# Routing weights of the expert layers by match_replace and a subtraction; both halves of the transposed norm copied by VectorE

**Profile.** How to read it: one execution, slowest core, us unless ns; L and a number is a source line. 1 busy time by engine, 2 the same in 40 slices (tenths; PEclk the granted TensorE clock), 3 DMA queues, 4 the chain that set the end, 5 groups by cost and what they waited for, 6 DMA issues and landing times.

```text
span 637.5 us, 11698 instructions; the slowest of 8 cores (627.3 to 637.5 us)
## 1 busy us (share of the span) xinstructions
PE 584.8 (92%) x4343; PEld 318.8 (50%) x4343; DVE 424.4 (67%) x729; ACT 392.5 (62%) x695; POOL 262.0 (41%) x253
## 2 busy tenths in 40 slices
PE   5987999999999799999999999678999999998896
PEld 2664545464575344444444454334555555555442
DVE  1366555141214449898998998968899999997541
ACT  4145342752543465877877778431899999998631
POOL 2000010000060004545454455463799998999400
PEclk9999997999999999999999999969999999999999
DMA  8962460019930312544535543682344444449002
GB/s 225 277 166 73 116 150 0 2 32 242 226 68 15 117 49 73 178 160 150 200 135 177 184 145 136 168 236 81 105 124 110 124 113 119 123 104 349 19 15 88
DMA packets 51337, 82.51 MB, mean 129 GB/s; under 512 B 6046, under 2 KB 38207, under 8 KB 51282
## 3 DMA queue, kind: packets, MB, share of 16 engines
q1 hardware_dynamic: 51282, 81.77, 44.3%
HBM read 62.98 MB, written 18.49 MB: 128 GB/s over the span
## 4 chain that ended last, share of the span: by engine, by line
PE 61%; issue 18%; DVE 11%; DMA 5%; POOL 3%; ACT 2%; SPq 0%; POOLq 0%; ACTq 0%; DVEq 0%
PE banks L1381 24%; PE banks L1730 11%; PE banks L1764 6%; DVE x_largest L1886 3%; PE banks L1391 3%; PE banks L1775 2%; PE banks L628 2%; DMA w_down<-in_f_w_down 2%; PE banks L623 2%; PE banks L77 2%; DMA k_parts<-k_part 2%; DVE x_r8T L1900 2%; PE banks L637 2%; PE banks L342 1%; POOL x_feature L1149 1%
## 5 line engine op out<-in xcount | busy, mean ns | idle before, releaser
L1381 PE MATMUL banks<-k_wkv,k_ctx 128*125 128x512 f32 x384 | 170.4, 593 | 1.3 <-ACT banks L1444 1.3
L1844 ACT ACTIVATE x_steps<-banks,x_bias,q_pair_scale 112x1000 uint16<-112x1000 f32 x96 | 113.7, 1184 | 29.6 <-PE banks L1730 25.4
L1886 DVE TENSOR_REDUCE x_largest<-banks 112x1 f32<-112x500 f32 x192 | 122.8, 674 | 13.0 <-PE banks L1730 11.8
L1730 PE MATMUL banks<-x_kS,q_qS 96*112 96x500 bf16 x384 | 113.3, 391 | 3.7 <-DVE x_largest L1886 3.6
L1381 PEld LDWEIGHTS banks<-k_wkv,k_ctx 128*125 128x125 f32 x384 | 69.5, 188 | 78.8 <-issue 78.6
L1519 POOL TENSOR_TENSOR k_k<-k_scale,k_whole 125x1536 f32<-125x1536 f32 x15 | 42.1, 2809 | 101.5 <-DVE k_whole L1564 98.5
L1878 POOL TENSOR_SCALAR values<-x_v_steps 125x256 f16<-125x256 f32 x72 | 77.6, 1078 | 6.3
L1873 POOL TENSOR_TENSOR x_v_steps<-values,k_row 125x256 f32<-125x256 f32 x96 | 68.4, 723 | 20.6 <-DVE values L1911 19.8
L1516 POOL TENSOR_TENSOR k_part<-k_rest,k_part 128x750 bf16<-128x750 f32 x30 | 47.3, 1578 | 39.2 <-ACT k_part L1464 35.5
L1764 PE MATMUL banks<-ident,x_steps 112*128 112x112 bf16 x768 | 53.8, 213 | 6.7 <-DVE x_r8T L1900 3.8
L1764 PEld LDWEIGHTS banks<-ident,x_steps 112*128 112x128 bf16 x768 | 44.0, 99 | 28.7 <-issue 13.4
(11 more groups left out here) (289 smaller groups left out, 867.2 us busy)
## 6 DMA issues: line engine op xcount, KB each, us to landing
x_kS<-k_parts SPq DMA_DIRECT2D x47, 375.0 KB, 3.6
k_parts<-k_part SPq DMA_DIRECT2D x45, 375.0 KB, 2.8
k_ctx<-in_all_ctxT SPq DMA_DIRECT2D x16, 750.0 KB, 4.8
w_in<-in_f_w_in SPq DMA_DIRECT2D x20, 384.0 KB
w_down<-in_f_w_down SPq DMA_DIRECT2D x20, 192.0 KB
w_in<-in_f_w_in SPq DMA_DIRECT2D x10, 352.0 KB
w_in<-in_f_w_in SPq DMA_DIRECT2D x6, 512.0 KB
w_down<-in_f_w_down SPq DMA_DIRECT2D x10, 176.0 KB
```

The lines of the kernel that those rows point to most:

```text
L1381: last = nc.tensor.matmul(self.kv_ps[t // 2 % self.PAIR_RING][:, t % 2, :], self.ctx[s % self.CTX_RING][:, c, j * KP:(j + 1) * KP], self.w ...
L1730: return self.P.nc.tensor.matmul(bank, self.queries.qS[:, g // self.NC, :], slot[:, at:at + KC], start=True, stop=True)
L1844: nc.scalar.activation(self.steps[g % 2][:, 0:self.CHUNK].rearrange("p (k n) -> p k n", k=2), self.score_ps[g % 2], ACT.Exp, bias=self.bia ...
L1886: nc.vector.tensor_reduce(self.largest[:, p % 2, 2 * c + k:2 * c + k + 1], self.first_bank(g, k), X_AXIS, ALU.max).then_inc(self.max_done, 1)
```

**Starting point.**

| | before |
|---|---|
| time, median of 3 (range) | 638.82 us (638.58 to 706.99) |
| span of the profiled execution, slowest core (all cores) | 637.5 us (627.3 to 637.5) |
| busy in it: PE, DVE, ACT, POOL | 92%, 67%, 62%, 41% |
| chain that ended last: PE, issue, DVE, DMA, POOL, ACT | 61%, 18%, 11%, 5%, 3%, 2% |
| router's logits read to `w_pair` written, FFN 0 / 1 / 2 / 3 | 74.69 to 78.00 / 133.80 to 137.71 / 196.56 to 200.58 / 612.30 to 615.87 us |
| PE idle before the first transpose of h, FFN 0 / 1 / 2 / 3 | 0.53 / 0.64 / 0.95 / none |
| xn's transposes done to router's product begun, FFN 2 | 195.33 to 195.91 us |

**Task.**

```python
def layer(x, l):                                   # l = 0..3, x: (B, S, D) = (8, 56, 256)
    x = x + tanh(g_xattn[l]) * xattn_l(layernorm(x), ctx_2048)   # ctx: 1500 keys a batch
    x = x + tanh(g_ffn[l])   * ffn_l(layernorm(x))
    return x

# ffn_l: every expert's gate/up/down product, summed with the weights of a router
# layer 0, E = 8:   p = softmax(top2(x @ Wr))                         weights p on the 2 chosen experts
# layer 1, E = 32:  p = softmax(x @ Wr); top8(p) / sum(top8(p))       on the 8 chosen
# layer 2, E = 8:   p = softmax(x @ Wr); top2(p), not renormalised;   and a shared expert with weight 1
# layer 3, E = 16:  p = sigmoid(x @ Wr); top2(p) / sum(top2(p));      and 2 shared experts with weight 1
h   = act(x @ Wg[e]) * (x @ Wu[e])
out = sum_e weight[e] * (h @ Wd[e])
```

**Change tried.**

`match_replace` writes the probabilities with the chosen ones replaced by 0, and probabilities minus that are the chosen ones alone; the scale by 1/sum goes into the instruction that writes `w_pair`. Layer 0 keeps its index compares and loses the copy through `w_blk`. The exponential (layers 1 and 2) and the sigmoid (layer 3) read the logits in PSUM, the exponential with the negated maximum as its bias. Instructions that do not need the one before no longer wait for it. The layer norm's two transposed halves, which VectorE and ScalarE copied one each, are copied by one VectorE instruction.

```diff
@@ -153,11 +153,11 @@
 
     def __init__(self, P, stage, bridge=(0, 0, None), bank=5, packed=False):
         self.P, self.n, self.bridge = P, stage + 1, bridge
-        self.turned = [P.ps[:, bank - c, 0:P2] for c in range(KT)]
-        self.taken, self.into = self.turned, [P.xnT[:, c, :] for c in range(KT)]
+        self.turned = [P.ps[:, bank - 1 + c, 0:P2] for c in range(KT)]
+        self.taken, self.into = P.ps[:, bank - 1:bank - 1 + KT, 0:P2], P.xnT[:]
         if packed:
-            self.taken = [t.rearrange("p (a t) -> p a t", a=2)[:, :, 0:S] for t in self.turned]
-            self.into = [P.xnT[:, c, 0:S2].rearrange("p (a t) -> p a t", a=2) for c in range(KT)]
+            self.taken = self.taken.rearrange("p c (a t) -> p c a t", a=2)[:, :, :, 0:S]
+            self.into = P.xnT[:, :, 0:S2].rearrange("p c (a t) -> p c a t", a=2)
 
     def vector(self, dve):
         P, nc, n = self.P, self.P.nc, self.n
@@ -169,28 +169,19 @@
         P.link(nc.vector.reciprocal(P.norm_rstd[:], P.norm_sd[:]))
         nc.vector.tensor_scalar(P.xn[:], P.x[:], P.norm_mean_var[:, 0:1], P.norm_rstd[:], ALU.subtract, ALU.mult).then_inc(P.norm_xn, 1)
         dve.wait_ge(P.norm_turned, n)
-        nc.vector.tensor_copy(self.into[0], self.taken[0]).then_inc(P.xnT_ready, 1)
+        nc.vector.tensor_copy(self.into, self.taken).then_inc(P.xnT_ready, 1)
 
     def scalar(self, act, next_function):
-        self.root(act, next_function)
-        self.copy(act)
-
-    def root(self, act, next_function):
         P, nc, n = self.P, self.P.nc, self.n
         P.load_table(ACT.Sqrt)
         act.wait_ge(P.norm_var, n)
         nc.scalar.activation(P.norm_sd[:], P.norm_var_eps[:], ACT.Sqrt).then_inc(P.norm_std, 1)
         P.load_table(next_function)
 
-    def copy(self, act):
-        P, nc, n = self.P, self.P.nc, self.n
-        act.wait_ge(P.norm_turned, n)
-        nc.scalar.activation(self.into[1], self.taken[1], ACT.Copy).then_inc(P.xnT_ready, 1)
-
     def tensor(self, pe):
         self.turn(pe)
         self.P.keep_busy(self.bridge[1], self.bridge[2])
-        pe.wait_ge(self.P.xnT_ready, 2 * self.n)
+        pe.wait_ge(self.P.xnT_ready, self.n)
 
     def turn(self, pe):
         P, nc, n = self.P, self.P.nc, self.n
@@ -393,13 +384,15 @@
         P, nc, F, k = self.P, self.P.nc, self.F, self.k
         gate_function = ACT.Gelu if self.biased else ACT.Silu
         self.norm.scalar(act, ACT.Sigmoid if self.routing == "sigmoid" else ACT.Exp)
-        act.wait_ge(P.logits_ready, k + 1)
         if self.routing == "softmax_of_top":
+            act.wait_ge(P.logits_ready, k + 1)
             nc.scalar.activation(self.share[:, 1:2], self.share[:, 0:1], ACT.Exp).then_inc(P.exp_ready, 1)
         elif self.routing == "sigmoid":
-            nc.scalar.activation(self.probs[:], self.logits[:], ACT.Sigmoid).then_inc(P.exp_ready, 1)
+            act.wait_ge(P.router_done, k + 1)
+            nc.scalar.activation(self.probs, self.logits_ps, ACT.Sigmoid).then_inc(P.exp_ready, 1)
         else:
-            nc.scalar.activation(self.probs[:], self.logits[:], ACT.Exp).then_inc(P.exp_ready, 1)
+            act.wait_ge(P.logits_ready, k + 1)
+            nc.scalar.activation(self.probs, self.logits_ps, ACT.Exp, bias=self.rowmax).then_inc(P.exp_ready, 1)
         P.load_table(gate_function)
 
         def gate(i):
@@ -456,60 +449,65 @@
 
     def route(self, dve):
 
+        if self.routing == "softmax_of_top":
+            self.route_top_logits(dve)
+        else:
+            self.route_top_probs(dve)
+
+    def route_top_logits(self, dve):
+
         P, nc, E, k, link = self.P, self.P.nc, self.E, self.k, self.P.link
-        logits, probs, tmp, w_e, top, share = self.logits, self.probs, self.tmp, self.w_e, self.top, self.share
-        rowsum, rowinv = self.rowsum, self.rowinv
+        logits, tmp, w_e, top, share = self.logits, self.tmp, self.w_e, self.top, self.share
         dve.wait_ge(P.router_done, k + 1)
         link(nc.vector.tensor_copy(logits[:], self.logits_ps))
-        if self.routing == "softmax_of_top":
-            ranked = logits
-            link(nc.vector.max(top[:], logits[:]))
-            nc.vector.tensor_tensor(share[:, 0:1], top[:, 1:2], top[:, 0:1], ALU.subtract).then_inc(P.logits_ready, 1)
-            dve.wait_ge(P.exp_ready, k + 1)
-            link(nc.vector.tensor_scalar(rowsum[:], share[:, 1:2], 1.0, None, ALU.add))
-            link(nc.vector.reciprocal(share[:, 0:1], rowsum[:]))
-            link(nc.vector.tensor_tensor(share[:, 1:2], share[:, 1:2], share[:, 0:1], ALU.mult))
+        link(nc.vector.max(top[:], logits[:]))
+        nc.vector.tensor_tensor(share[:, 0:1], top[:, 1:2], top[:, 0:1], ALU.subtract).then_inc(P.logits_ready, 1)
+        dve.wait_ge(P.exp_ready, k + 1)
+        link(nc.vector.tensor_scalar(self.rowsum[:], share[:, 1:2], 1.0, None, ALU.add))
+        link(nc.vector.reciprocal(share[:, 0:1], self.rowsum[:]))
+        link(nc.vector.tensor_tensor(share[:, 1:2], share[:, 1:2], share[:, 0:1], ALU.mult))
+        link(nc.vector.max_index(self.top_at[:], top[:], logits[:]))
+        link(nc.vector.tensor_copy(self.top_at_f[:], self.top_at[:]))
+        for r, to in ((0, w_e), (1, tmp)):
+            link(nc.vector.tensor_scalar(to[:], P.iota[:, 0:E], self.top_at_f[:, r:r + 1], share[:, r:r + 1], ALU.is_equal, ALU.mult))
+        link(nc.vector.tensor_tensor(w_e[:], w_e[:], tmp[:], ALU.add))
+        by_pair = w_e.rearrange("p (i t) -> p i t", t=2)
+        for t in range(2):
+            link(nc.vector.tensor_copy(self.w_pair[t * TP:(t + 1) * TP, :], by_pair[t * TP:(t + 1) * TP, :, t]))
+
+    CHOSEN = {"top8": 8, "softmax": 2, "sigmoid": 2}
+
+    def route_top_probs(self, dve):
+
+        P, nc, E, k, link = self.P, self.P.nc, self.E, self.k, self.P.link
+        probs, tmp, w_e, top, chosen = self.probs, self.tmp, self.w_e, self.top, self.CHOSEN[self.routing]
+        dve.wait_ge(P.router_done, k + 1)
+        if self.routing != "sigmoid":
+            nc.vector.tensor_reduce(self.rowmax, self.logits_ps, X_AXIS, ALU.max, negate=True).then_inc(P.logits_ready, 1)
+        pairs = self.per * E // 2
+        if pairs < self.n // 2:
+            nc.vector.memset(self.w_pair[:, pairs:], 1.0)
+        if self.biased:
+            nc.vector.memset(self.w_blk[:, self.per * E:], 1.0)
+        dve.wait_ge(P.exp_ready, k + 1)
+        if self.routing == "softmax":
+            nc.vector.tensor_reduce(self.rowsum, probs, X_AXIS, ALU.add)
+        link(nc.vector.max(top[:], probs))
+        if self.routing != "softmax":
+            nc.vector.tensor_reduce(self.rowsum, top[:, 0:chosen], X_AXIS, ALU.add)
+        if chosen < 8:
+            link(nc.vector.memset(top[:, chosen:], -1.0))
+        link(nc.vector.match_replace(tmp, top[:], probs, 0.0))
+        nc.vector.reciprocal(self.rowinv, self.rowsum)
+        link(nc.vector.tensor_tensor(w_e, probs, tmp, ALU.subtract))
+        if self.per == 2:
+            link(nc.vector.tensor_scalar(self.w_pair[:, 0:pairs], w_e, self.rowinv, None, ALU.mult))
         else:
-            ranked = probs
-            if self.routing == "sigmoid":
-                nc.vector.tensor_copy(tmp[:, 0:1], logits[:, 0:1]).then_inc(P.logits_ready, 1)
-                dve.wait_ge(P.exp_ready, k + 1)
-            else:
-                link(nc.vector.tensor_reduce(self.rowmax[:], logits[:], X_AXIS, ALU.max))
-                nc.vector.tensor_scalar(logits[:], logits[:], self.rowmax[:], None, ALU.subtract).then_inc(P.logits_ready, 1)
-                dve.wait_ge(P.exp_ready, k + 1)
-                link(nc.vector.tensor_reduce(rowsum[:], probs[:], X_AXIS, ALU.add))
-                link(nc.vector.reciprocal(rowinv[:], rowsum[:]))
-                link(nc.vector.tensor_scalar(probs[:], probs[:], rowinv[:], None, ALU.mult))
-            link(nc.vector.max(top[:], probs[:]))
-            if self.routing == "softmax":
-                link(nc.vector.tensor_copy(share[:], top[:, 0:2]))
-            elif self.routing == "sigmoid":
-                link(nc.vector.tensor_reduce(rowsum[:], top[:, 0:2], X_AXIS, ALU.add))
-                link(nc.vector.reciprocal(rowinv[:], rowsum[:]))
-                link(nc.vector.tensor_scalar(share[:], top[:, 0:2], rowinv[:], None, ALU.mult))
-        if self.routing == "top8":
-            link(nc.vector.tensor_reduce(rowsum[:], top[:], X_AXIS, ALU.add))
-            link(nc.vector.reciprocal(rowinv[:], rowsum[:]))
-            link(nc.vector.match_replace(tmp[:], top[:], probs[:], -1.0))
-            link(nc.vector.tensor_tensor(tmp[:], tmp[:], probs[:], ALU.not_equal))
-            link(nc.vector.tensor_tensor(tmp[:], tmp[:], probs[:], ALU.mult))
-            link(nc.vector.tensor_scalar(w_e[:], tmp[:], rowinv[:], None, ALU.mult))
-        else:
-            link(nc.vector.max_index(self.top_at[:], top[:], ranked[:]))
-            link(nc.vector.tensor_copy(self.top_at_f[:], self.top_at[:]))
-            for r, to in ((0, w_e), (1, tmp)):
```

(23 more changed lines are left out.)

**After the run.** Run time went down by 0.54%.

The changed kernel takes 634.75 us (median of 20 runs) against 638.64 for the one before, run beside it: ratio 0.9946, 95% interval 0.9924 to 0.9967; of 638.64 us that is 3.5 us less (2.1 to 4.9). In some executions one group of four cores, 0 to 3 or 4 to 7, runs slower as a whole, whatever the kernel; those are left out of the ratio and of every comparison here, but not of the two medians.

What follows compares the result with a forecast made beforehand. TensorE's fixed order was taken to bound the kernel where the change acts. Gaps of 0.6 and 0.9 us plus FFN 0's 0.2 give 1.7 off, norm copies add 0.2: net 1.5 off 638.8, so 637.4 us, range 635.6 to 639.3.

Steps and rivals of the forecast that it cites:

- the layer norm's copies: Attention 1, 2 and FFN 0, 1: 0.5 us added; attention 0 and FFN 2, 3: some taken off; together 0.2 us added.
- the two gaps: TensorE's idle time before the first transpose of h in FFN 1 and 2: both close, about 0.6 and 0.9 us.
- Only the gap counts, not the chain's length: FFN 1 and 2: shorter routing is worth only TensorE's 0.64 and 0.95 us gaps, though the chain shrinks by more.
- FFN 3 gives nothing, since TensorE comes from the up products without a gap: FFN 3: the transpose follows the up products with no gap, so shorter routing is worth nothing.
- FFN 0 gains 0.2 us by the missing copy: FFN 0 routing: loses only the copy through `w_blk`, 0.2 us with its hop, against a gap of 0.53.
- The wait for a weight load in FFN 2 moves with the rest and gives nothing back: FFN 2: the 2.06 us wait follows a slot freed by the first down product; the load moves earlier, giving nothing back.
- the rival: FFN 1 and 2: weight loads land when memory allows, gaps return as DMA waits, norm copies stay: 639.3 us; no separate chance.

**Why the prediction had the cause right and the size wrong.**

The main cause of the measured outcome is TensorE's wait for h behind a chain of small VectorE instructions. In FFN 1 and 2 TensorE, whose order is fixed, stood idle before the first transpose of h, which needs the routing weights; with the shorter chain the stretch from the router's product to that transpose fell from 4.99 to 4.19 us and from 5.07 to 3.96, and by 0.21 in FFN 0: 2.1 us. A kernel with the new routing alone took 3.0 us less than before (ratio 0.9953, interval 0.9923 to 0.9984), 2.0 +- 0.25 us less in the mean over its cores. The new layer norm copy alone gave 0.4 +- 0.35 us in that mean.

The prediction had 1.5 us less by its sum (637.4 us), and the measured time lies below its range. Two terms of its sum were wrong: the layer norm's copies, which it had as a cost of 0.2 us and which gave 0.4, and the two gaps, which it had as 1.5 us and which gave 1.9. The rest of the difference it had no term for.

Point by point:

- *Only the gap counts, not the chain's length.* Right. The chain from the logits to the weights lost 2.0, 2.4 and 1.9 us in FFN 1, 2 and 3 (1.7 and 1.5 to 2 were estimated for FFN 1 and 2), and TensorE got 0.80, 1.11 and nothing. Without the four `keep_busy` products, which fill TensorE's time before the transpose and write to a spare bank, the transpose came another 0.88 and 0.75 us sooner: at least that much of the shortening was hidden behind them.
- *FFN 3 gives nothing, since TensorE comes from the up products without a gap.* Right: 5.51 us before and after.
- *FFN 0 gains 0.2 us by the missing copy.* Right: 0.21.
- *The gaps are worth 0.6 and 0.9 us.* Too small by 0.2 each. I read them as the idle time shown before the transpose (0.64 and 0.95 us), and rounded down. That idle time is counted from the end of the `keep_busy` products, which is modelled; in the changed kernel the transpose starts 0.17 us before that end. Idle time and overlap together, 0.81 and 1.12, are what was gained. The Trainium skill, Perfetto Trace Analysis, section "Tensor Engine Instruction", says that a matmul's end in a profile is computed from its size, not observed; this trace agrees, with an instruction that starts 0.17 us before the end of the one ahead of it on the same engine.
- *One VectorE copy of both halves adds 0.14 us in attention 1 and 2 and FFN 0 and 1, and takes off 0.2 in attention 0 and 0.06 in FFN 2 and 3: 0.2 us more in all.* This is the step that failed in its sign. It added 0.13 in FFN 0 and 1 and gave what was said in attention 0 and in FFN 2 and 3, but in attention 1 the way from xn's transposes to the query projection got 0.07 us shorter and attention 2 as a whole 0.16 us, and FFN 1 behind its first transpose 0.10 to 0.14. I had read rows of FFN 2 and 3 only, and took the other norms for parallel copies. In attention 1 and 2 ScalarE's half stood behind a table load of 1.28 us, and in attention 2 also ahead of the exponentials that feed GpSimd, and TensorE waits for GpSimd's last features at the end of that stretch. By these steps all norm terms together gave 0.4 us instead of costing 0.2. The Trainium skill, ScalarE: Activation LUTs, section "What ACT_TABLE_LOAD costs", gives about 1283 ns for the load itself and about 2.66 us for the whole switch. This trace agrees with the load, 1.28 us, and not with the switch: the next activation starts 0.01 us behind the load's end (171.87 + 1.28 = 173.15, then 173.16, in the rows below).
- *The wait for a weight load in FFN 2 moves with the rest and gives nothing back.* Half right. The load does move with the first transpose of h, which it follows by 1.97 us before and 1.93 after. But the 2.06 us were read on one core, and the wait differs from core to core: three of eight cores had it in the profile before (0.93 to 2.06 us), one in a profile of the changed kernel (0.73), four in another (0.59 to 1.32), none with the new routing alone. With that load cut down to almost nothing the kernel before lost 0.4 or 1.2 us of mean span, +- 0.6, the changed one 0.2 +- 0.35. So the change may have given some of it back; no run shows how much.
- *The closed gaps may reappear as waits for DMA.* That was the rival. In the profiles of the change itself they did not: FFN 1 has no such wait, and FFN 3's are 1.6 and 1.5 us a core, as before (1.5). They did when the four `keep_busy` products were left out as well: 0.81 and 0.45 us in two cores of FFN 1, 2.1 us a core in FFN 3. TensorE's next steps then came 1.6 us sooner in all, and the mean over the cores stayed at 629.2 us.

The steps sum to 2.6 us where the prediction had 1.5: 0.4 more by the gaps, 0.6 by the norm's copies and ScalarE's freed time, and 0.1 behind h. The measured 3.5 us (2.1 to 4.9) holds that sum. The mean over the cores fell by 2.9 +- 0.25 us. The clock does not explain that fall: the time spent at half of TensorE's clock (twice the span times what the granted clock lacks of 1, since in these runs' traces a stretch has either the full clock or half of it) is 28.4 us a core before and 28.1 and 28.7 in two sets of runs of the changed kernel.

The time is that of the slowest core, and how far this core lies above the mean of the eight (its lead) fell too, from 5.4 to 4.3 us. That second part is not explained. A wait for FFN 2's last weights was the candidate, and taking it away did not lower the lead (4.2 against 4.1 us within groups of four cores). Nor does it go with the routing alone: the changed kernel without the `keep_busy` products before the transpose has a lead of 5.4 us again.

The granted clocks show much of what sets the cores apart, though not why it changed. In the kernel before, a core's span is 0.41 us longer for each microsecond that it spends at half clock (correlation 0.84 over the eight cores of 27 runs). The slowest core had 9.8 +- 0.7 us more of it than the mean core, and 10.1 +- 1.0 and 12.2 +- 1.7 us with the norm's copy alone and without the `keep_busy` products, the other kernels with a lead over 5. In the three sets with a lead of 4.3 us it had 5.1 to 5.2, +- 1.2 to 1.7. But this doesn't hold throughout: the eight runs of the kernel before that stand beside the cut load have 5.9 +- 1.7 us with a lead of 5.2, and the changed kernel with the load cut has 8.7 +- 1.1 with a lead of 4.0. So the lead's change may be chance in where the half-clock stretches fall, and no run isolated it.

ScalarE's rows of attention 2 show the freed time. The kernel before, the half copy between the table's arrival and the exponentials:

```profile
171.65 0.20 ACT L182 ACTIVATE norm_sd<-norm_var_eps 128x1 f32<-128x1 f32 x1 [0.67 <-DVE norm_var_eps L167]
171.87 1.28 ACT L88 ACT_TABLE_LOAD   x1
173.16 0.20 ACT L88 ACTIVATE table_trials<-consts 1x1 f32<-1x1 f32 x1
173.27 0.25 ACT L188 ACTIVATE xnT<-banks 128x128 f32<-128x128 f32 x1
173.43 1.04 ACT L1119 ACTIVATE x_feature<-x_feature 125x1024 f32<-125x1024 f32 x1
```

The changed kernel, where they follow directly, 1.62 us behind the root instead of 1.78:

```profile
170.13 0.20 ACT L178 ACTIVATE norm_sd<-norm_var_eps 128x1 f32<-128x1 f32 x1 [0.66 <-DVE norm_var_eps L167]
170.35 1.28 ACT L88 ACT_TABLE_LOAD   x1
171.65 0.20 ACT L88 ACTIVATE table_trials<-consts 1x1 f32<-1x1 f32 x1
171.75 1.04 ACT L1116 ACTIVATE x_feature<-x_feature 125x1024 f32<-125x1024 f32 x1
```

TensorE's wait at the end of that chain, in the kernel before:

```profile
184.37 0.71 PE L1059 MATMUL banks<-x_feature_v,x_feature 125*128 125x128 f32 x4 [0.77 <-POOL x_feature L1149]
```

and in the changed one:

```profile
182.70 0.71 PE L1056 MATMUL banks<-x_feature_v,x_feature 125*128 125x128 f32 x4 [0.77 <-POOL x_feature L1146]
```

**What to carry to other kernels.**

Size a gain on a side chain by the gap that it leaves on the engine that sets the end, and take that gap from start to start of two instructions, not from a modelled end. When work moves from one engine to another, look at what stood around it at every place where it occurs, not at one: here an instruction that looked like the cheap half of a parallel pair was late in six of eight norms, by 0.24 us in four of them and by 0.36 and 0.75 in two. With eight cores and a time set by the slowest, steps compared over all cores resolve hundredths of a microsecond where the ratio resolves one or two. But a step that comes sooner is not yet a shorter kernel: 1.6 us of such steps, freed by leaving out filling products, did not reach the mean over the cores.

**What the hardware showed beside that.**

- A VectorE copy of 128x256 floats out of two PSUM banks took 0.42 us, one of 128x128 0.29: the second half costs 0.13 us when it is joined to the first.
- Reading the logits from PSUM in the exponential, with a per-row bias, took 0.29 us against 0.23 from SBUF without one (128x32), and made a copy and a subtraction of 0.19 and 0.24 us unnecessary (FFN 1).
- Stretches at half of TensorE's full clock (the granted clock at 0.5, so 1.2 instead of 2.4 GHz) in attention 1 are all 10.2 us long in these two profiles and make that stage 2 us longer (44.8 to 46.9 us). They fell on 3 of 8 cores in the profile before and on 6 of 8 in that of after, so they worked against the gain there.
- Taking about 1 us of filling products away in three places left the mean of the cores' spans where it was, 629.2 us, though TensorE's next step came 0.88 and 0.75 us sooner in two of them.
